# Seven weight pairs from the output projection on, other step orders, and four raw value buffers in a transformer layer on eight cores

## The chip, the cores and the metric

The kernel runs on the 8 cores of one Trainium2 chip, as one program with different data. The time is the device time of the slowest core, in microseconds (us). The cores do not talk to each other: each computes 256 of the 2048 output tokens.

## The reference

One pre-norm transformer layer on x of shape (4, 512, 1024), in float32:

```python
x = x + attention(layernorm(x))      # 32 heads of 32, causal; Wq, Wk, Wv, Wo (1024x1024) with biases
h = layernorm(x)                     # no scale, no shift
# dequantized weights: a 4-bit code per weight picks from its row's table of 16 (lut4);
# tokens whose |h| exceeds 64 use 8-bit codes and tables of 256 (lut8)
w_l[o, i] = lut4[o, code4[o, i]];  w_h[o, i] = lut8[o, code8[o, i]]
x = x + where(norm(h) > 64, h @ w_h.T, h @ w_l.T) + bias
```

## The kernel before

**Data and precision.** Two cores share a batch of 512 tokens: each normalizes all four token tiles of 128, makes keys and values for all of them and queries for its own two (OWN = 2). Every matmul operand of the projections is split into a high part (a rounding to fp32r, on ACT: `split_hi`, line 623 or 628) and a low part (raw minus high, on DVE or POOL: `split_lo`, line 377), and a product is three matmuls: high x high, high x low, low x high. Weights come in 40 chunks of 128 x 1024: 0 and 1 are q and k of head group 0, 2 to 9 the values (V_CHUNK), 10 to 23 q and k of groups 1 to 7, 24 to 31 the output projection (WO_CHUNK), 32 to 39 the last layer (F_CHUNK), whose chunks are not loaded but lie in `ffn_w`.

**Rings.** A chunk's raw values go to one of RAW_RING = 2 buffers `w_raw`; chunk n may be loaded when chunk n - 2 has its low part. Its pair w_hi, w_lo is one of RING = 3; `split_hi(n)` waits until PE has used chunk n - 3 (`w_used`). The last three output chunks have raw places of their own in `late`, which also holds x1 (the residual of both own tiles), bo and fbias spread over 128 partitions, and which lies over xT_hi and part of xT_lo. So `load_late` on SP waits for the last projection (`w_used` 24).

**Order.** There is no dynamic schedule: each engine has its program written out, and waits on semaphores. PE does q and k of group 0, the eight value chunks (24 matmuls of 512 columns each, all eight PSUM banks), q of group 1, the scores of head 0, k of group 1. Then come SLOTS = 37 slots; slot s < 32 handles head s: PE does scores(s+1), the transposes of the maximum (`fill`), half a slot's share of the next projections, `attend` (the product with values) for a pair in even slots, head transposes in odd ones, `scores_turned(s)`, the rest of the share, then an output step if the slot has one, then further transposes. DVE does `maximum(s+1)`, a lookup step, the division of a head pair, further lookup steps, a `split_lo`, the low parts of q and k. POOL does leaves of the lookup, `negative(s+1)`, a `split_lo`. ACT does, in this order: the copy of the maximum into the stack (line 696), high parts of q and k, leaves, `split_hi`, the copy of the value product (pair_out), a group's high part, exp (line 726, probs), copies of turned weights, remaining leaves. Projections end in slot 22. The transposes share one bank, tr_ps, and PE may fill it only when the use before is copied out (`tr_free`), in the order of PLAN.

**The lookup.** The last layer's weights are built by 12 DVE steps for each of 8 output tiles (96 in all: 4 `spread`s, one low bit, 7 selects by copy_predicated) from 8 `leaf` rows, on ACT (j even) or POOL (j odd), and for tile 2 partly on DVE. 34 steps (DQ_BEFORE) come before the slots, then 7 in four slots; `leaves_of_chunk` ties early leaves to the splits of chunks 3, 5, 7, 8 and 10. When a tile is complete, PE transposes it in two halves, one in a slot.

**Output projection and last layer.** `output_step(kt, t)` is six matmuls of 512 columns for chunk 24 + kt and own tile t. Before: tile 1 of chunks 0 to 2 in slots 26, 28, 30, tile 0 of these in slots 32 to 34, then chunks 3 and 4 for both tiles, 5 to 7 for tile 0, the last weight transposes, 5 to 7 for tile 1. Tile 0 is summed in the score banks, tile 1 in q_ps and k_ps. Then on DVE `x1_statistics(t)` (add the residual, bn_stats), on POOL `rstd`, on DVE `x1_normalize(t)`, on PE `turn_x1(t)`, on ACT the high part, on DVE `x1_lo(t)`; and the last layer with the same kind of steps, chunks 32 to 39.

## Time and profile before

| | |
|---|---|
| time, median of 3 runs (lowest, highest) | 324.35 us (322.66, 324.83) |
| the profiled execution: time | 322.99 us |
| its span on the cores | 316.5 to 321.1 us |
| PE busy, page's core | 269.7 us (84%) |
| DVE | 230.9 us (72%) |
| ACT | 165.0 us (51%) |
| POOL | 140.6 us (44%) |
| moved by DMA | 32.42 MB, mean 101 GB/s |

The page is that of core 6; the other views are of core 0, whose span is the same 321.1 us. "Span" is from the first to the last instruction of a core; the time holds 1.9 us more. Busy shares are means over stages with different limits, so they say little; the stages have to be read one by one. PE's matmuls overlap by a part of their length, so their pitch is read from the starts. PEclk is the granted clock of TensorE as a share of its full 2.4 GHz.

### The profile page before, as it was taken

What the parts mean: (1) busy time and instruction counts of PE and PEld (TensorE: products, weight loads), DVE (VectorE), ACT (ScalarE), POOL (GpSimd) and SP (SyncE); (2) the same over time, 40 slices, a digit from 0 to 9 for tenths busy, and PEclk for the clock granted to TensorE, in tenths of its full rate; (3) what the DMA queues carried; (4) which work ended last, traced back from release to release, by engine and by line L of the source; (5) the groups of instructions that cost most, each with busy time, mean ns of one, the idle gap of its engine ahead of it and who ended that gap; (6) DMA issues with size and microseconds to landing.
All of it is one profiled execution on the core that took longest, in us unless ns stands there. A gap on an engine that the chain in (4) does not pass through costs nothing.

```text
span 321.1 us, 4437 instructions; the slowest of 8 cores (316.5 to 321.1 us)
## 1 busy us (share of the span) xinstructions
PE 269.7 (84%) x1593; PEld 211.6 (66%) x1593; DVE 230.9 (72%) x301; ACT 165.0 (51%) x217; POOL 140.6 (44%) x167
## 2 busy tenths in 40 slices
PE   0589999995978999999898998977688796959992
PEld 0578887873867777876677777754466564737871
DVE  3665979956997479876859679967857379396441
ACT  1533673374715587646846858287425671243510
POOL 3563552523326529354566545635647140147000
PEclk9999999998699999999999999998969797787997
DMA  6913463413225437055162551706890000000012
GB/s 196 223 66 133 139 162 117 140 22 109 76 65 134 144 84 196 10 123 166 28 162 91 131 158 45 200 37 147 264 301 27 0 0 2 0 0 0 2 58 80
DMA packets 16386, 32.42 MB, mean 101 GB/s; under 512 B 7652, under 2 KB 7652, under 8 KB 16360
## 3 DMA queue, kind: packets, MB, share of 16 engines
q1 hardware_dynamic: 16360, 32.08, 35.3%
q8 instruction: 15, 0.25, 0.3%
q14 instruction: 11, 0.09, 0.1%
HBM read 21.59 MB, written 1.05 MB: 70 GB/s over the span
## 4 chain that ended last, share of the span: by engine, by line
PE 25%; DVE 13%; POOL 10%; issue 7%; ACT 7%; SPq 4%; DMA 3%; DVEq 0%; POOLq 0%; ACTq 0%
PE score_ps L1229 6%; SPq L421 4%; PE pv_ps L1142 4%; PE k_ps L1093 4%; POOL look L528 3%; POOL max_cols L541 3%; DMA w_raw<-w_chunks 3%; DVE w_lo L377 2%; POOL w_lo L377 2%; PE q_ps L1229 2%; DVE look L816 2%; PE q_ps L1093 2%; DVE row_max L802 2%; PE k_ps L1229 2%; POOL max_cols L543 1%
## 5 line engine op out<-in xcount | busy, mean ns | idle before, releaser
L528 POOL TENSOR_SCALAR look<-low_bit,lut_diff,lut 128x1024 f32<-128x1024 f32 x30 | 49.1, 1642 | 52.8 <-DVE look L816 28.8
L541 POOL TENSOR_SCALAR max_cols<-row_max 128x2 fp32r<-128x2 f32 x32 | 28.2, 880 | 62.6 <-DVE row_max L802 62.6
L816 DVE COPY_PREDICATED look<-masks,look 128x1024 int32<-128x1024 uint16 x32 | 45.0, 1406 | 12.8 <-POOL look L528 9.5
L623 ACT ACTIVATE w_hi<-w_raw 128x1024 fp32r<-128x1024 f32 x29 | 30.6, 1057 | 24.1 <-DMA w_raw<-w_chunks 20.0
L816 DVE COPY_PREDICATED ffn_w<-masks,look 128x1024 int32<-128x1024 uint16 x24 | 38.0, 1581 | 0.6
L726 ACT ACTIVATE probs<-st_ps 128x768 f32<-128x768 f32 x32 | 26.0, 811 | 11.6 <-PE st_ps L1128 11.3
L649 ACT ACTIVATE look<-low_bit,lut,lut_diff 128x1024 f32<-128x1024 f32 x22 | 27.2, 1238 | 8.3 <-DVE ffn_w L816 8.0
L1093 PE MATMUL k_ps<-xT_hi,w_hi 128*128 128x512 f32 (+1 forms) x72 | 28.4, 395 | 1.3 <-POOL w_lo L377 1.3
L829 DVE TENSOR_TENSOR masks<-words,places 128x1024 uint16<-128x1024 uint16 x32 | 28.4, 903 | 0.1
L1142 PE MATMUL pv_ps<-probs,values 128*33 128x256 f32 (+1 forms) x256 | 27.3, 362 | 1.1 <-ACT probs L726 1.1
L377 POOL TENSOR_TENSOR w_lo<-w_raw,w_hi 128x1024 fp32r<-128x1024 f32 x10 | 24.8, 2481 | 7.3 <-ACT w_hi L623 5.4
L377 DVE TENSOR_TENSOR w_lo<-w_raw,w_hi 128x1024 fp32r<-128x1024 f32 x19 | 23.7, 1246 | 5.8 <-ACT w_hi L623 5.8
L1093 PE MATMUL q_ps<-xT_hi,w_hi 128*128 128x256 f32 x64 | 21.9, 343 | 7.0 <-ACT values L685 4.5
L801 DVE TENSOR_REDUCE row_max<-score_ps 128x1 f32<-128x256 f32 x32 | 13.4, 419 | 19.5 <-PE score_ps L1114 19.5
L1093 PE MATMUL k_ps<-xT_hi,w_lo 128*128 128x512 f32 (+1 forms) x72 | 26.6, 370 | 0.0
L1093 PE MATMUL k_ps<-xT_lo,w_hi 128*128 128x512 f32 (+1 forms) x72 | 26.6, 369 | 0.0
L696 ACT ACTIVATE stack<-tr_ps 4x256 fp32r<-4x256 f32 x32 | 12.1, 377 | 25.8 <-PE tr_ps L1155 25.6
L1142 PEld LDWEIGHTS pv_ps<-probs,values 128*33 128x33 f32 x256 | 14.7, 121 | 12.4 <-issue 4.6
L1155 PE MATMUL tr_ps<-identr,max_cols 128*100 128x128 f32 x64 | 12.5, 279 | 12.0 <-POOL max_cols L543 4.1
L802 DVE TENSOR_REDUCE row_max<-score_ps 128x1 f32<-128x512 f32 x32 | 21.8, 682 | 0.0
L1125 PE MATMUL st_ps<-stack 100*128 100x128 f32 (+1 forms) x128 | 21.5, 292 | 0.0
L1093 PE MATMUL q_ps<-xT_lo,w_hi 128*128 128x256 f32 x64 | 20.0, 312 | 0.0
(196 smaller groups left out, 676.1 us busy)
## 6 DMA issues: line engine op xcount, KB each, us to landing
w_raw<-w_chunks SPq DMA_DIRECT2D x29, 512.0 KB, 4.0
stack<-qk_parts SPq DMA_DIRECT2D x96, 96.0 KB, 2.1
ffn_w<-x SPq DMA_DIRECT2D x4, 512.0 KB, 4.6
late<-w_chunks SPq DMA_DIRECT2D x3, 512.0 KB, 12.3
late<-x SPq DMA_DIRECT2D x2, 512.0 KB, 4.2
out<-values SPq DMA_DIRECT2D x4, 256.0 KB, 3.1
words<-qweight SPq DMA_DIRECT2D x8, 64.0 KB, 3.0
late<-bo SPq DMA_DIRECT2D x1, 512.0 KB, 5.7
```

The costliest lines, as they stand in the source:

```text
L377: eng.tensor_tensor(lo, raw, hi, ALU.subtract).then_inc(w_lo_done[by_vector(n)], 1)
L528: pool.tensor_scalar(look_buffer(o, LEAF_TO[j]).bitcast(F32), low_bit[:, :], lut_diff[:, o, j:j + 1], lut[:, o, 2 * j:2 * j + 1], ALU.mult ...
L541: pool.tensor_scalar(hi, row_max[par][:, :], -1.0, None, ALU.mult).then_inc(neg_max_hi, 1)
L623: act.activation(w_hi[n % RING][:, :], raw_chunk(n), ACT.Copy).then_inc(w_hi_done, 1)
L649: act.activation(look_buffer(o, LEAF_TO[j]).bitcast(F32), low_bit[:, :], ACT.Identity, bias=lut[:, o, 2 * j:2 * j + 1], scale=lut_diff[:, ...
L726: act.activation(probs[s % PROBS][:, :], st_ps[:, 0:6 * P], ACT.Exp, scale=SCALE)\
L802: dve.tensor_reduce(row_max[par][:, 1:2], score_ps[:, 512:1024], AXIS.X, ALU.max).then_inc(max_done, 1)
L816: dve.copy_predicated(dst, masks[plane][:, :], src).then_inc(dq_done, 1)
L829: dve.tensor_tensor(masks[plane][:, :].rearrange("p (s h) -> p s h", s=SPAN), halves.unsqueeze(1).to_broadcast([P, SPAN, D // SPAN]), plac ...
L1093: return pe.matmul(proj_bank(n % 2)[:, t0:t1], w[:, kt * P:(kt + 1) * P], xt[:, kt, t0:t1], start=start, stop=(i == STEPS - 1 and t1 == (Q ...
L1142: mm = pe.matmul(pv_ps[rows, q0:QN], values[:, tile, 2 * pair + place, :], probs[(2 * pair + place) % PROBS][:, at:at + QN - q0], start=(i ...
L1229: mm = pe.matmul(banks[OUT_BANKS[2 * t + half]], a[:, kt, tokens], w[:, half * 512:(half + 1) * 512], start=(kt == 0 and part == 0), stop= ...
```

## The change

- The raw values of the value chunks get four buffers of their own (V_RAWS; they lie over attT_hi and attT_lo, which are empty then); all other chunks use the two of `w_raw` by n % 2. The three late raw places go, with their semaphores. SP issues chunks 2 to 5, then 10 and 11, then 6, and later loads in an order that follows from it. From chunk 27 on loads stand behind `load_late` on SP, in slots 24, 26, 28, 30 and behind the loop.
- From chunk 24 on there are seven pairs (PAIRS_LATE): the three of the ring, one over qk_parts, two over xT_hi, one in the stacks; x1T moves from xT_lo to the stacks, and `late` to xT_lo. `split_hi` gets the waits that belong to this. Splits of output chunks now all go by `chunk_of_slot`: 27 to 31 on ACT in slots 26, 28, 30, 32, 34, their low parts one slot later (28 on POOL, the others on DVE).
- The four constant rows of the stacks come by two DMAs from POOL straight from memory, where two ACT copies of 4 x 3072 and an SP load did it.
- 30 lookup steps come before the slots, then two a slot, so the last is in slot 32 instead of 35. The leaves of chunks 8 and 10 move to 9 and 11, and ACT does those of chunk 11 after the fourth of its eight value copies.
- Output steps: tile 0 of chunks 0 to 4 in slots 23, 25, 27, 29, 31; then (0,1) in 32, (5,0) and (1,1) in 33, (2,1) and (6,0) in 35; behind the loop (3,1), (7,0), the last weight transposes, tile 1 of chunks 4 to 7. Tile 0 is summed in q_ps and k_ps, tile 1 in the score banks.
- Last layer: tile 0 of chunks 0 to 4, turn_x1(1), tile 0 of 5 and 6, tile 1 of 0 and 1, tile 0 of 7, tile 1 of 2 to 7. The order of splits and normalization on DVE and ACT follows. POOL adds fbias to the residual only after both tiles' low parts.

```diff
+V_RAWS = 4
-RAW_LAST = F_CHUNK - 3
+PAIRS_LATE = RING + 4
+def raw_home(n):
+    return RAW_RING + (n - V_CHUNK) % V_RAWS if V_CHUNK <= n < V_CHUNK + KT else n % RAW_RING
+def raw_uses(n):
+    return sum(raw_home(i) == raw_home(n) for i in range(n))
...
-DQ_BEFORE = DQ_FIRST * DQ_OPS - 2
+DQ_BEFORE = DQ_FIRST * DQ_OPS - 6
-DQ_FOUR_SLOTS = 7
+DQ_FOUR_SLOTS = 8
+def pair_home(n):
+    return (n - WO_CHUNK) % PAIRS_LATE if n >= WO_CHUNK else n % RING
...
-    if s >= HEADS:
-        return WO_CHUNK + RING + s - HEADS if s < HEADS + RING else None
-    return n if s % 2 == 0 and n < WO_CHUNK + RING else None
+    return n if s % 2 == 0 and n < F_CHUNK else None
...
-    first = {3: (0, 0, 4), 5: (0, 4, 8), 7: (1, 0, 4), 8: (1, 4, 8), 10: (2, 0, 4)}
+    first = {3: (0, 0, 4), 5: (0, 4, 8), 7: (1, 0, 4), 9: (1, 4, 8), 11: (2, 0, 4)}
...
-    return V_CHUNK <= n < SLOT_CHUNK - 2 or n >= WO_CHUNK + RING or n > V_CHUNK and n % 2 == 1
+    return V_CHUNK <= n < SLOT_CHUNK - 2 or n >= WO_CHUNK + RING + 2 or n > V_CHUNK and n % 2 == 1
...
-        base = (nc.sbuf_base + 31) // 32 * 32
-        late = nc.alloc_sbuf_tensor_at("late", [P, (4 + F_CHUNK - RAW_LAST) * D], F32, offset=base)
+        late_base = (nc.sbuf_base + 31) // 32 * 32
+        late = nc.alloc_sbuf_tensor_at("late", [P, 4 * D], F32, offset=late_base)
...
-        w_hi = [sb(f"w_hi{i}", [P, D], F32R) for i in range(RING)]
-        w_lo = [sb(f"w_lo{i}", [P, D], F32R) for i in range(RING)]
+        w_hi = [sb(f"w_hi{i}", [P, D], F32R)[:, :] for i in range(RING)]
+        w_lo = [sb(f"w_lo{i}", [P, D], F32R)[:, :] for i in range(RING)]
+        qk_base = (nc.sbuf_base + 31) // 32 * 32
+        w_parts = nc.alloc_sbuf_tensor_at("w_parts", [P, 2, D], F32R, offset=qk_base)
+        stack_base = (nc.sbuf_base + 31) // 32 * 32
+        w_stack = nc.alloc_sbuf_tensor_at("w_stack", [P, 2, D], F32R, offset=stack_base)
+        x1T = nc.alloc_sbuf_tensor_at("x1T", [P, 2, KT, QN], F32R, offset=stack_base + 2 * D * 4)
+        xT_pairs = [xT_hi[:, 2 * i:2 * i + 2, :].rearrange("p k t -> p (k t)") for i in range(4)]
+        w_hi += [w_parts[:, 0], xT_pairs[0], xT_pairs[2], w_stack[:, 0]]
+        w_lo += [w_parts[:, 1], xT_pairs[1], xT_pairs[3], w_stack[:, 1]]
+        att_base = (nc.sbuf_base + 31) // 32 * 32
+        early = nc.alloc_sbuf_tensor_at("early", [P, V_RAWS, D], F32, offset=att_base)
+        raws = [w[:, :] for w in w_raw] + [early[:, i] for i in range(V_RAWS)]
...
-        x1T = xT_lo[:, :, :].rearrange("p (part k) (two t) -> p part (k two) t", part=2, two=2)
...
-        OUT_BANKS = (0, 1, 4, 5)
+        OUT_BANKS = (4, 5, 0, 1)
...
-        rows_loaded = sem("rows_loaded")
-        w_loaded = [sem(f"w_loaded{i}") for i in range(RAW_RING)]
-        w_last_loaded = [sem(f"w_last_loaded{i}") for i in range(F_CHUNK - RAW_LAST)]
+        w_loaded = [sem(f"w_loaded{i}") for i in range(RAW_RING + V_RAWS)]
...
-            if n < RAW_LAST:
-                return w_raw[n % RAW_RING][:, :]
-            return late[:, (4 + n - RAW_LAST) * D:(5 + n - RAW_LAST) * D]
+            return raws[raw_home(n)]
...
-            hi, lo = w_hi[n % RING][:, :].bitcast(F32), w_lo[n % RING][:, :]
+            hi, lo = w_hi[pair_home(n)].bitcast(F32), w_lo[pair_home(n)]
...
-                if n >= RAW_RING:
-                    wait_low(sp, n - RAW_RING)
-                sp.dma_start(w_raw[n % RAW_RING][:, :], w_chunks[n]).then_inc(w_loaded[n % RAW_RING], 16)
+                if raw_uses(n):
+                    wait_low(sp, max(i for i in range(n) if raw_home(i) == raw_home(n)))
+                sp.dma_start(raw_chunk(n), w_chunks[n]).then_inc(w_loaded[raw_home(n)], 16)
...
-                for n in range(RAW_LAST, F_CHUNK):
-                    sp.dma_start(raw_chunk(n), w_chunks[n]).then_inc(w_last_loaded[n - RAW_LAST], 16)
...
-            sp.dma_start(probs[0][0:ROWS - ROW_MASK, :], rows).then_inc(rows_loaded, 16)
-            for n in range(2, 6):
+            for n in range(V_CHUNK, V_CHUNK + V_RAWS):
+            for n in range(V_CHUNK + KT, V_CHUNK + KT + RAW_RING):
+                load_w(n)
+            load_w(V_CHUNK + V_RAWS)
-            load_w(6)
-            for n in range(7, QK_CHUNK + 2):
+            for n in range(V_CHUNK + V_RAWS + 1, V_CHUNK + 2 * V_RAWS):
-            for n in range(QK_CHUNK + 2, QK_CHUNK + 5):
-                load_w(n)
+            load_w(QK_CHUNK + 4)
-                if s % 2 == 0 and n < WO_CHUNK + RING:
+                if s % 2 == 0:
...
-            for n in range(WO_CHUNK + RING, RAW_LAST):
-                load_w(n)
+            load_w(F_CHUNK - 1)
...
+            for i in range(2):
+                pool.dma_start(stack_of[i][ROW_MASK:ROWS, :, :],
+                               rows.unsqueeze(1).to_broadcast([ROWS - ROW_MASK, GH, QN + SEQ])).then_inc(rows_set, 16)
...
+            pool.wait_ge(x_lo_done, 2 * (TILES + OWN))
...
-                if n >= RING:
+                if n >= WO_CHUNK + PAIRS_LATE:
+                    act.wait_ge(w_used, n - PAIRS_LATE + 1)
+                elif n == WO_CHUNK + RING:
+                    for pair in range(2):
+                        act.wait_ge(stacked[pair], GROUPS * 6 * 16)
+                elif n in (WO_CHUNK + RING + 1, WO_CHUNK + RING + 2):
+                    act.wait_ge(w_used, WO_CHUNK)
+                elif n == WO_CHUNK + RING + 3:
+                    act.wait_ge(st_done, (GROUPS - 1) * GH)
+                elif n >= RING:
-                    if n < RAW_LAST:
-                        act.wait_ge(w_loaded[n % RAW_RING], (n // RAW_RING + 1) * 16)
-                    else:
-                        act.wait_ge(w_last_loaded[n - RAW_LAST], 16)
-                    act.activation(w_hi[n % RING][:, :], raw_chunk(n), ACT.Copy).then_inc(w_hi_done, 1)
+                    act.wait_ge(w_loaded[raw_home(n)], (raw_uses(n) + 1) * 16)
+                    act.activation(w_hi[pair_home(n)], raw_chunk(n), ACT.Copy).then_inc(w_hi_done, 1)
-                    act.activation(w_hi[n % RING][:, :].rearrange("p (o i) -> p o i", i=P),
+                    act.activation(w_hi[pair_home(n)].rearrange("p (o i) -> p o i", i=P),
...
-                if n in (6, 9):
-                    act.wait_ge(rows_loaded, 16)
-                    act.activation(stack_of[n % 2][ROW_MASK:ROWS, :, :],
-                                   probs[0][0:ROWS - ROW_MASK, :].unsqueeze(1)
-                                   .to_broadcast([ROWS - ROW_MASK, GH, QN + SEQ]), ACT.Copy).then_inc(rows_set, 1)
-                    if leaf_engine(o, j) == BY_SCALAR:
+                    if leaf_engine(o, j) == BY_SCALAR and n < QK_CHUNK + 3:
+                if b == EVACUATE[TILES]:
+                    for o, j in leaves_of_chunk(QK_CHUNK + 3):
+                        if leaf_engine(o, j) == BY_SCALAR:
+                            leaf(o, j)
...
-            for n in range(WO_CHUNK + 2 * RING, F_CHUNK):
-                split_hi(n)
-            for n in range(F_CHUNK, F_CHUNK + RING):
-                split_hi(n)
-            for t in range(OWN):
+            def x1_hi(t):
+            for n in range(F_CHUNK, F_CHUNK + 5):
+                split_hi(n)
+            x1_hi(0)
+            for n in range(F_CHUNK + 5, F_CHUNK + 7):
+                split_hi(n)
+            x1_hi(1)
-            for n in range(F_CHUNK + RING, CHUNKS):
-                split_hi(n)
+            split_hi(F_CHUNK + 7)
...
-            for n in range(WO_CHUNK + 2 * RING, F_CHUNK):
-                if by_vector(n):
-                    split_lo(dve, n)
...
+            split_lo(dve, F_CHUNK + 1)
+            split_lo(dve, F_CHUNK + 2)
+            x1_lo(0)
-            x1_lo(0)
-            split_lo(dve, F_CHUNK + 1)
+            split_lo(dve, F_CHUNK + 3)
+            split_lo(dve, F_CHUNK + 4)
-            split_lo(dve, F_CHUNK + 2)
+            split_lo(dve, F_CHUNK + 5)
-            split_lo(dve, F_CHUNK + RING)
+            split_lo(dve, F_CHUNK + 6)
-            split_lo(dve, F_CHUNK + RING + 1)
-            split_lo(dve, F_CHUNK + RING + 2)
+            split_lo(dve, F_CHUNK + 7)
-            split_lo(dve, F_CHUNK + RING + 3)
-            split_lo(dve, F_CHUNK + RING + 4)
...
-                return w_hi[n % RING], w_lo[n % RING]
+                return w_hi[pair_home(n)], w_lo[pair_home(n)]
...
-                w = ((w_hi, w_hi, w_lo)[part])[qk_chunk(n) % RING]
+                w = ((w_hi, w_hi, w_lo)[part])[pair_home(qk_chunk(n))]
...
-                    pe.wait_ge(rows_set, 2)
+                    pe.wait_ge(rows_set, 2 * 16)
...
-                    if kt == 0 and t == OUT_BANKS[2] // 2:
+                    if kt == 0 and t == OUT_BANKS[0] // 2:
...
-                if t == (OWN - 1 if kt < RING else 0):
+                if t == 0:
-                    if t == OWN - 1:
+                    if t == 0:
-                if t == (0 if kt < RING else OWN - 1):
+                if t == OWN - 1:
-            early = {HEADS - 2 * (RING - kt): (kt, OWN - 1) for kt in range(RING)}
-            early.update({HEADS + kt: (kt, 0) for kt in range(RING)})
+            early = {HEADS - 9: [(0, 0)], HEADS - 7: [(1, 0)], HEADS - 5: [(2, 0)], HEADS - 3: [(3, 0)],
+                     HEADS - 1: [(4, 0)], HEADS: [(0, 1)], HEADS + 1: [(5, 0), (1, 1)],
+                     HEADS + 3: [(2, 1), (6, 0)], HEADS + 4: [(3, 1)]}
...
-                if s in early:
-                    output_step(*early[s])
+                if s < HEADS + 4:
+                    for step in early.get(s, []):
+                        output_step(*step)
-            ahead = range(KT - RING, KT)
-            for kt, t in ([(kt, t) for kt in range(RING, KT - RING) for t in range(OWN)]
-                          + [(kt, t) for t in range(OWN) for kt in ahead]):
-                if (kt, t) == (ahead[0], OWN - 1):
-                    for s in (SLOTS, SLOTS + 1):
-                        for use in fills_of_slot[s]:
-                            fill(*use)
-                output_step(kt, t)
+            output_step(3, 1)
+            output_step(7, 0)
+            for s in (SLOTS, SLOTS + 1):
+                for use in fills_of_slot[s]:
+                    fill(*use)
+            for kt in range(4, KT):
+                output_step(kt, 1)
...
-            turn_x1(0)
-            for t in range(OWN):
-                pe.wait_ge(x_lo_done, 2 * (TILES + t + 1))
-                for kt in range(RING):
-                    if (kt, t) == (RING - 1, 0):
-                        turn_x1(1)
-                    mm = token_layer(F_CHUNK, kt, t, x1T_hi, x1T_lo, None)
-                    if t == OWN - 1:
-                        mm.then_inc(w_used, 1)
-            for kt, t in ([(kt, t) for kt in range(RING, KT - RING) for t in range(OWN)]
-                          + [(kt, t) for t in range(OWN) for kt in ahead]):
+            def last_step(kt, t):
-                if (kt, t) == (RING + 1, OWN - 1):
+            turn_x1(0)
+            pe.wait_ge(x_lo_done, 2 * (TILES + 1))
+            for kt in range(KT - 3):
+                last_step(kt, 0)
+            turn_x1(1)
+            last_step(KT - 3, 0)
+            last_step(KT - 2, 0)
+            pe.wait_ge(x_lo_done, 2 * (TILES + OWN))
+            last_step(0, 1)
+            last_step(1, 1)
+            last_step(KT - 1, 0)
+            for kt in range(2, KT):
+                last_step(kt, 1)
+                if kt == 3:
```

## Rows read from the trace of the kernel before

**Rows 1.** Stretches of core 0: busy by engine (instructions), PEclk, DMA share, GB/s
```profile
28.00:77.50 49.50, 49.01 (x225) 39.34 (x223) 39.19 (x36) 24.44 (x19) 17.61 (x12) 1.00 0.39 115
...
99.30:216.00 116.70, 107.90 (x793) 85.12 (x791) 89.02 (x131) 73.50 (x107) 66.24 (x68) 1.00 0.43 117
216.00:254.50 38.50, 29.21 (x198) 20.78 (x198) 28.21 (x41) 22.34 (x34) 20.59 (x21) 0.87 0.55 155
```

**Rows 2.** Timeline of PE, core 0: start, us, what, [idle before it <-releaser]
```profile
82.16 0.55 PE L1093 MATMUL q_ps<-xT_hi,w_hi 128*128 128x256 f32 x1 [4.51 <-ACT values L685]
...
97.17 0.39 PE L1155 MATMUL tr_ps<-identr,max_cols 128*100 128x128 f32 x2 [0.83 <-POOL max_cols L543]
```

**Rows 3.** Timeline of ACT, core 0, ahead of the value copies
```profile
78.22 1.24 ACT L649 ACTIVATE ffn_w<-low_bit,lut,lut_diff 128x1024 f32<-128x1024 f32 x1 [6.80 <-DVE low_bit L838]
...
81.44 0.57 ACT L685 ACTIVATE values<-q_ps 128x512 f32<-128x512 f32 x1
```

**Rows 4.** PE writing q_ps alone, by stretch: PE busy (x), PEclk, DMA
```profile
82.00:87.40 5.40, 5.24 (x24) 0.50 0.39 73
94.10:95.60 1.50, 1.41 (x12) 1.00 0.00 0
```

**Rows 5.** DVE groups, 99.3 to 216: busy us, mean ns | idle, releaser
```profile
L816 DVE COPY_PREDICATED look<-masks,look 128x1024 int32<-128x1024 uint16 x13 | 17.5, 1346 | 6.4 <-POOL look L528 4.9 <-ACT look L649 1.1 <-issue 0.2
...
L829 DVE TENSOR_TENSOR masks<-words,places 128x1024 uint16<-128x1024 uint16 x15 | 14.6, 981 | 0.1
L801 DVE TENSOR_REDUCE row_max<-score_ps 128x1 f32<-128x256 f32 x23 | 9.7, 420 | 16.8 <-PE score_ps L1114 16.8
```

**Rows 6.** Timeline of DVE, core 0, a vector leaf
```profile
85.51 0.81 DVE L821 TENSOR_SCALAR look<-low_bit,lut_diff,lut 128x1024 f32<-128x1024 f32 x1
```

**Rows 7.** Timeline of SP's queue, core 0, end of the projections
```profile
218.42 8.21 SPq L421 DMA_DIRECT2D stack<-qk_parts  x12
...
228.25 0.43 SPq L431 DMA_DIRECT2D late<-fbias  x1
228.73 1.76 SPq L433 DMA_DIRECT2D late<-w_chunks  x3
```

**Rows 8.** DMA issues of core 0: KB each, median us to landing
```profile
w_raw<-w_chunks SPq DMA_DIRECT2D x29, 512.0 KB, 4.2
...
late<-w_chunks SPq DMA_DIRECT2D x3, 512.0 KB, 13.8
...
late<-fbias SPq DMA_DIRECT2D x1, 512.0 KB, 12.0
```

**Rows 9.** DMA issues of core 1
```profile
late<-fbias SPq DMA_DIRECT2D x1, 512.0 KB, 8.6
```

**Rows 10.** Timeline of ACT, core 0, in slots 26 to 31
```profile
225.67 0.38 ACT L696 ACTIVATE stack<-tr_ps 4x256 fp32r<-4x256 f32 x1 [0.51 <-PE tr_ps L1155]
...
228.76 0.81 ACT L726 ACTIVATE probs<-st_ps 128x768 f32<-128x768 f32 x1 [0.34 <-PE st_ps L1128]
...
253.71 0.81 ACT L726 ACTIVATE probs<-st_ps 128x768 f32<-128x768 f32 x1
```

**Rows 11.** Line 1229 alone (steps), one stretch: PE busy (x), PEclk, DMA
```profile
279.20:283.60 4.40, 4.37 (x18) 1.00 0.00 0
```

**Rows 12.** Timeline of PE, core 0, the end
```profile
271.41 0.48 PE L1229 MATMUL score_ps<-w_hi,attT_hi 128*128 128x512 f32 x1 [1.91 <-DVE w_lo L377]
...
288.65 0.58 PE L1229 MATMUL score_ps<-w_hi,xT_lo 128*128 128x512 f32 x1 [2.73 <-DVE xT_lo L982]
...
315.06 0.40 PE L1229 MATMUL k_ps<-w_hi,xT_lo 128*128 128x512 f32 x1
```

**Rows 13.** Timeline of DVE, core 0, the end
```profile
277.81 1.29 DVE L968 TENSOR_TENSOR late<-score_ps,late 128x512 f32<-128x512 f32 x2 [2.69 <-PE score_ps L1229]
...
283.60 1.18 DVE L780 TENSOR_SCALAR look<-late,ln_mv,ln_rs 128x1024 f32<-128x1024 f32 x1 [0.36 <-POOL ln_rs L523]
...
290.39 3.22 DVE L780 TENSOR_SCALAR look<-late,ln_mv,ln_rs 128x1024 f32<-128x1024 f32 x1 [0.63 <-POOL ln_rs L523]
```

## The prediction

> **What bounds the kernel now.** I read the cores first (316.5 to 321.1 us; everything below is core 0, at 321.1), then a table of stretches, then PE's, ACT's and DVE's timelines wherever PE was idle, last SP's issues and their landings. The reader is to see three regimes [rows 1]. From 28 to 77.5 PE is busy 49.0 of 49.5 us: PE-bound. From 99.3 to 216 (slots 0 to 22, with the projections mixed in) PE is busy 107.9 of 116.7, so waits cost at most 8.8 there. From 216 (slot 23 on) PE has only the heads left, 29.2 of 38.5 at a granted clock of 0.87: the chain scores, maximum, negated maximum, transposes, ACT's stack copy, turned scores, exp sets the pace. Behind it the output projection, the normalization and the last layer follow one another. Between the first two regimes lies a hole: PE waits 4.51 us for ACT's first value copy [rows 2], because ACT had sat 6.80 us at a leaf that needs DVE's low bits and copied values only after it [rows 3].
>
> **The change, part by part.** The sum is made against the profiled execution: span 321.1, time 322.99. The median of 324.35 is 1.4 above it.
>
> *Ahead of the heads.* The two ACT leaves move behind the fourth value copy, chunk 11 is split before the copies. The last value matmul ends at 82.16 - 4.51 = 77.65. One copy (0.57) and two handovers later, at 78.4, PE restarts: 3.8 earlier. Its 24 q matmuls took 5.24 at half clock after the hole; 12 at full clock take 1.41 [rows 4], 24 take 2.8. Gone with the hole: another 2.4. So the first scores come 6.1 earlier. Then 24 k matmuls as before, and beside them POOL's split of chunk 12, the first maximum and its negation; I get the first maximum's transposes at 89.7 instead of 97.17 [rows 2], 7.5 earlier. Slot 0 then waits for chunk 14, whose buffer is free when chunk 12 is split (87.6) and whose load takes 4.2 [rows 8]: 1.0 back. I take 6.5 gained. Bounds: 3.8 (if PE stays slow) and 8. The two row copies that go from ACT, and the four raw value buffers, lie beside the PE-bound matmuls: 0. The two POOL DMAs that take their place are an operation that the trace of POOL doesn't show; POOL waits some 5 us at that point for the first statistics, which hides them. If it doesn't, they cost about two issues of SP (12 took 8.21 [rows 7]) on the start's chain: bounds 0 and 1.4; I take 0.
>
> *Lookup work in slots 0 to 22.* Four fewer lookup steps precede the heads, so four vector leaves and more steps fall into the slots: 46 instead of 40 steps in slots 0 to 22. Selects are 1.35, spreads 0.98 [rows 5], a vector leaf 0.81 [rows 6]: 6 x 1.2 + 4 x 0.8 = 10.4 us of DVE. The cover is DVE's own waits for scores, 16.8 [rows 5]; without it the cost would be 10.4. Bounds 0 and 10.4; the cover is the larger, so I take 0.8. Slot 23 is reached 5.7 earlier.
>
> *A load moved past a queue.* This decides. Chunk 27's raw values used to be wanted at slot 32. Now ACT splits it in slot 26, ahead of that slot's value-product copy and exp. SP still issues in its own order: 12 stack DMAs of the last group (218.42 to 226.63), x1 twice, bo, fbias (228.25), and only then, under slot 24, chunk 27. That is exactly the place of the first late chunk of before [rows 7]. fbias lands at 228.25 + 12.0 = 240.25; the three chunks behind it landed 13.8 after their issues in the median [rows 8], some 1.5 apart: chunk 27 lands at about 241.8. ACT will want it from about 226, after its stack copy at 225.67 [rows 10]: it stands 15 us. Queued behind it are the value-product copy, exp of slot 26 and the stack copy of slot 27; PE waits for these from slot 27's head transposes on, DVE for PE. Split (1.06), product copy and handovers put exp of slot 26 at 243.6 instead of 228.76 [rows 10]: 14.8. A select in place of a spread in slot 23 delays the last stack DMAs by 0.5: 15.3 lost. Bounds: 11.5 (core 1's fbias landed after 8.6 [rows 9]) and 16.5. Chunk 28 lands 1.5 later, chunks 29 to 31 are loaded well before their splits.
>
> The Trainium skill (DMA: Bandwidth & Descriptors, Anatomy of one DMA) fits one DMA as about 2.0 us plus its bytes at 436 GB/s. As an estimate from that page, five queued loads take 8 us, chunk 27 lands at 234.7 and the sum comes out 7 us lower; the 12.0 of the fourth load speaks against it.
>
> *Slots 27 to 31.* From exp of 26 to exp of 31 it took 253.71 - 228.76 = 24.95 [rows 10]. I walked the queues in order, with exp of 26 at 0. Scores 28 and the maximum of 27 are ready, so exp of 27 is at 3.0. Output step, weights' transposes and copy, maximum, ACT's split of 28, product and group copies: exp of 28 at 9.5. Weights' copy and two leaves on ACT (1.24 each): exp of 29 at 14.1. A leaf, the split of 29, the product copy: exp of 30 at 19.7. A leaf, head transposes, turned scores: exp of 31 at 22.2. Gain 2.7; bounds 0 and 4.5.
>
> *The end.* An output step is six matmuls, 18 in 4.37 [rows 11]: 1.4. Between exp of 31 and the start of the first residual addition (277.81 [rows 13]) stood 24.1 us: three steps in the slots and seven behind them, with waits for the splits of chunks 29 to 31 (the longest 1.91 [rows 12]). Now it is (4,0), attend and seven more steps up to (7,0), with their inputs split by then but for about 1.2 us of waits: 14.6. Gain 9.5. From there, normalize starts 5.8 later as before [rows 13], 0.8 more for two splits ahead of it; with transposes, ACT's and DVE's halves the last layer starts 10.7 after the addition, as before (288.65 [rows 12]). Tile 1's chain now lies under seven steps of tile 0. But I see three new waits on PE: 1.7 ahead of the first step (before 2.73), 2 for chunk 38 (its low half is behind x1_lo(1) on DVE), 1.3 for chunk 39 (its pair is free only after step (0,1)); twice about 1.5 at half clock behind them. POOL's residual additions move behind x1_lo(1), so the second normalize takes 1.2 instead of 3.2 [rows 13]; that is in it. From addition to last matmul: 39.9 instead of 315.46 - 277.81 = 37.7 [rows 12]. Lost 2.2; net gain 7.3, bounds 4 and 11. The outputs behind it stay.
>
> Sum: -5.7 + 15.3 - 2.7 - 7.3 = -0.4. Span 320.7, time 322.6, against the median 323.9; I round it to 323.5.
>
> **The rivals.**
> A (forecast, 0.38): the stall in slot 26 eats the gains ahead of and behind it. 319 to 327.
> B (0.34): the queue ahead of chunk 27 moves faster, so ACT stands 7 us or less. For it: core 1's 8.6. Against: core 0 is one of the slowest, and the slowest counts. 323.5 - 7 = 316.5; wholly hidden, 323.5 - 14 = 309.5. The page's rate above is this case.
> C (0.24), slower: the stall is whole and the slots after it don't catch up, because PE restarts at half clock and DVE has the splits of 27 and 29 ahead of each next maximum. Five slots of 5.5 instead of 4.4: +5.5, time 329. It decides from 0.8 us a slot on. Against: before, slots 27 and 28 were slowed by leaves that now lie earlier.
> D (0.04): nothing moves by over 2 us. The hole of 4.51 speaks against it.
>
> **How the numbers follow.** The range reaches from B's middle to beyond C: 313 to 330, with about 0.1 outside at each end. 1% is about what a measurement of this kernel can tell from no change. Faster by over 1% (under 321.1): B and a little of A, 0.36. Within 1%: the rest of A, D and B's edge, 0.38. Slower (over 327.6): C and a little of A, 0.26.
>
> **What would show it.** First maximum's transposes near 90, exp of slot 23 near 210. One ACT wait of over 10 us for a w_raw DMA in slot 26, with PE idle. 22 us from there to exp of 31, 14.6 from that to the residual addition. Three short PE waits in the last layer; normalize 1.2 both times. I am wrong if chunk 27 has landed when ACT asks for it, or if PE's waits for DVE grow in slots 0 to 22.

## The result and the profile after

The changed kernel is slower. A ratio is the time over that of the kernel before on the same chip, with its 95% interval. Some executions fall into a slower state, with a lower granted clock on one die, and no ratio counts them.

| | before | after |
|---|---|---|
| time on the same chip, median (lowest, highest) | 323.5 us (322.16, 324.83) | 331.34 us (330.16, 332.42) |
| ratio | | 1.0215 [1.0166, 1.0263] |
| spans of the cores, profiled execution | 316.5 to 321.1 us | 318.4 to 330.0 us |
| PE busy, page's core | 269.7 us (84%) | 265.7 us (81%) |
| DVE, ACT, POOL | 230.9, 165.0, 140.6 us | 230.7, 158.6, 149.2 us |

Over the whole execution PE and DVE are no busier than before, so the time lost is mostly waits. I cut each core's execution at the same events: the start of the second token tile's statistics on DVE, of exp in slots 0, 3, 21, 23, 24, 25, 26 and 31, and of the first residual addition, all read from the timelines. Every stage below is the median of the eight cores, in us. The lines below "after" are runs of the next section.

| | stats | exp 0 | 0-3 | 3-21 | 21-23 | 23-24 | 24-25 | 25-26 | 26-31 | 31-add | add-end | span |
|---|---|---|---|---|---|---|---|---|---|---|---|---|
| before | 7.2 | 98.6 | 14.7 | 90.5 | 10.8 | 5.7 | 2.6 | 4.7 | 24.7 | 23.7 | 43.5 | 319.4 |
| after | 9.3 | 92.9 | 16.7 | 95.0 | 12.0 | 9.5 | 3.1 | 12.4 | 23.6 | 16.2 | 44.4 | 325.0 |
| r0 | 8.8 | 91.9 | 16.7 | 95.3 | 12.0 | 9.4 | 3.1 | 12.3 | 23.7 | 16.2 | 44.2 | 325.5 |
| e1 | 8.7 | 91.7 | 16.7 | 95.5 | 12.0 | 9.4 | 3.1 | 5.2 | 27.9 | 16.2 | 44.3 | 321.7 |
| e2 | 7.5 | 90.3 | 16.7 | 96.0 | 12.2 | 9.4 | 3.1 | 13.5 | 23.8 | 16.2 | 43.5 | 325.3 |
| e3 | 9.4 | 98.9 | 14.0 | 89.5 | 10.5 | 11.3 | 2.6 | 11.7 | 22.1 | 21.6 | 45.3 | 327.8 |
| e4 | 9.4 | 92.4 | 16.6 | 96.7 | 12.0 | 4.1 | 3.8 | 14.9 | 23.6 | 16.2 | 43.6 | 325.0 |
| e5 | 8.3 | 91.8 | 16.7 | 95.5 | 12.2 | 9.3 | 3.2 | 3.9 | 29.1 | 20.1 | 43.8 | 326.1 |
| e6 | 7.2 | 90.7 | 16.7 | 95.0 | 12.1 | 4.8 | 3.8 | 7.3 | 24.4 | 18.9 | 44.2 | 317.8 |
| e7 | 7.3 | 90.6 | 15.0 | 94.3 | 10.3 | 5.7 | 2.8 | 8.1 | 22.5 | 19.6 | 45.2 | 314.6 |
| e8 | 9.4 | 93.0 | 14.9 | 94.4 | 10.6 | 11.3 | 2.8 | 12.5 | 22.0 | 17.1 | 43.5 | 322.2 |
| b1 | 7.4 | 98.6 | 14.1 | 90.2 | 10.4 | 5.7 | 2.6 | 4.4 | 24.6 | 24.1 | 43.9 | 318.4 |
| b2 | 7.2 | 96.3 | 17.1 | 95.8 | 12.0 | 4.1 | 4.0 | 5.9 | 22.7 | 20.2 | 43.9 | 322.7 |

The stall that the prediction speaks of is there. First ACT's timeline in slot 26, on the page's core 6:

```profile
233.21 0.38 ACT L726 ACTIVATE stack<-tr_ps 4x256 fp32r<-4x256 f32 x1 [0.94 <-PE tr_ps L1182]
245.08 1.06 ACT L654 ACTIVATE w_parts<-w_raw 128x1024 fp32r<-128x1024 f32 x1 [11.50 <-DMA w_raw<-w_chunks]
246.16 0.38 ACT L744 ACTIVATE pair_out<-pv_ps 128x256 f32<-128x256 f32 x1
246.44 0.81 ACT L756 ACTIVATE probs<-st_ps 128x768 f32<-128x768 f32 x1
```

and the queue of SP on that core, which answers to [rows 7]:

```profile
220.91 8.56 SPq L441 DMA_DIRECT2D stack<-qk_parts  x12
229.51 1.06 SPq L449 DMA_DIRECT2D late<-x  x2
230.62 0.43 SPq L450 DMA_DIRECT2D late<-bo  x1
231.09 0.62 SPq L451 DMA_DIRECT2D late<-fbias  x1
231.75 45.70 SPq L425 DMA_DIRECT2D w_raw<-w_chunks  x5
```

with the landings that answer to [rows 8]:

```profile
w_raw<-w_chunks SPq DMA_DIRECT2D x24, 512.0 KB, 4.6
...
late<-bo SPq DMA_DIRECT2D x1, 512.0 KB, 9.0
late<-fbias SPq DMA_DIRECT2D x1, 512.0 KB, 12.2
```

fbias lands at 231.09 + 12.2 = 243.3 and ACT starts on chunk 27 at 245.08, after standing 11.50 us. The cores differ: fbias took 7.4 to 12.2 us, and ACT stood 5.8, 5.8 and 6.2 us on cores 0, 1 and 5, 7.8 on core 4 and 10.2 to 11.5 on the other four.

PE's and DVE's timelines around it (same core, lines with a wait) show two more waits, which the prediction had not counted:

```profile
220.98 0.76 PE L1256 MATMUL q_ps<-w_hi,attT_hi 128*128 128x512 f32 x1 [3.09 <-issue]
...
238.58 0.55 PE L1138 MATMUL score_ps<-stack 98*128 98x256 f32 x1 [3.25 <-DVE row_max L833]
```

```profile
236.24 1.29 DVE L847 COPY_PREDICATED look<-masks,look 128x1024 int32<-128x1024 uint16 x1 [3.51 <-POOL look L545]
```

The first is output step (0,0) in slot 23. The profile names no releaser for it; its code waits for all low parts of q and k (`qk_lo_done`, 2 * GROUPS), and DVE makes the last of them at the end of that slot (220.13 + 0.75 = 220.88 on this core; PE goes on at 220.98). Exp 23 to exp 24 grew from 5.7 to 9.5. The second is a lookup select that waits for its POOL leaf, with the next maximum queued behind it on DVE. PE waits 3.24 to 3.27 us for that maximum on all eight cores; here this lies within ACT's 11.50 us.

For slots 0 to 22, which the prediction had taken as covered, the stretch of core 0 from exp 0 to exp 23 (columns as in [rows 1]):

```profile
93.10:219.80 126.70, 112.40 (x794) 89.23 (x793) 100.24 (x140) 76.98 (x111) 65.61 (x68) 0.96 0.40 107
```

and its DVE groups, against [rows 5]:

```profile
L847 DVE COPY_PREDICATED look<-masks,look 128x1024 int32<-128x1024 uint16 x16 | 23.4, 1464 | 6.1 <-POOL look L545 6.0
...
L860 DVE TENSOR_TENSOR masks<-words,places 128x1024 uint16<-128x1024 uint16 x16 | 12.9, 823 | 0.0
L832 DVE TENSOR_REDUCE row_max<-score_ps 128x1 f32<-128x256 f32 x23 | 9.7, 423 | 11.8 <-PE score_ps L1141 11.8
L869 DVE TENSOR_SCALAR low_bit<-masks 128x1024 f32<-128x1024 uint16 x4 | 6.2, 1548 | 0.0
```

DVE is busy 100.24 us instead of 89.02, 11.2 more, close to the 10.4 of the prediction. But of its waits for scores, 16.8 us before, 11.8 are still there, and all its idle time went only from 116.7 - 89.0 = 27.7 to 126.7 - 100.2 = 26.5. So the stretch grew by 11.2 - 1.2 = 10.0 us on this core.

Counted on PE, the 10.0 us are 4.5 of slower matmuls (107.9 to 112.4 us busy) and 5.5 of waits (8.8 to 14.3). The waits of PE that grew most in this stretch are those for the maximum and its negation (us in total, times, longest), before and after:

```profile
PE tr_ps L1155 <- POOL max_cols L543: 1.7, 2, 0.8
...
PE score_ps L1111 <- DVE row_max L802: 0.2, 1, 0.2
```

```profile
PE tr_ps L1182 <- POOL max_cols L560: 4.6, 4, 1.9
...
PE score_ps L1138 <- DVE row_max L833: 2.2, 2, 1.1
```

### The profile page after: what moved, and what is told of

Its sections match the earlier page's. It is cut to its first block, busy times and chain, and to the rows that moved or that the text cites. A ratio compares the mean times of both kernels' runs of the same rounds, so it can differ in the third digit from the quotient of the medians.

```text
span 330.0 us, 4437 instructions; the slowest of 8 cores (318.4 to 330.0 us)
## 1 busy us (share of the span) xinstructions
PE 265.7 (81%) x1593; PEld 210.3 (64%) x1593; DVE 230.7 (70%) x300; ACT 158.6 (48%) x215; POOL 149.2 (45%) x170
## 4 chain that ended last, share of the span: by engine, by line
PE 25%; DVE 24%; POOL 14%; DMA 11%; issue 10%; ACT 8%; SPq 8%; DVEq 0%; ACTq 0%; POOLq 0%
DMA w_raw<-w_chunks 9%; SPq L441 7%; PE k_ps L1120 6%; DVE look L847 5%; POOL look L545 4%; PE score_ps L1256 4%; DVE ffn_w L847 3%; DVE w_lo L397 3%; DVE masks L860 3%; DMA ffn_w<-x 2%; POOL max_cols L558 2%; PE q_ps L1256 2%; PE q_ps L1120 2%; PE k_ps L1256 2%; PE pv_ps L1169 2%
## 5 line engine op out<-in xcount | busy, mean ns | idle before, releaser
L545 POOL TENSOR_SCALAR look<-low_bit,lut_diff,lut 128x1024 f32<-128x1024 f32 x30 | 51.6, 1723 | 42.9 <-DVE low_bit L869 31.0
L847 DVE COPY_PREDICATED ffn_w<-masks,look 128x1024 int32<-128x1024 uint16 x24 | 39.4, 1642 | 0.6
L654 ACT ACTIVATE w_hi<-w_raw 128x1024 fp32r<-128x1024 f32 x20 | 21.2, 1059 | 28.3 <-DMA w_raw<-w_chunks 24.5
L756 ACT ACTIVATE probs<-st_ps 128x768 f32<-128x768 f32 x32 | 25.9, 810 | 10.6 <-PE st_ps L1155 10.2
L1120 PE MATMUL k_ps<-xT_hi,w_hi 128*128 128x512 f32 (+1 forms) x72 | 29.1, 404 | 1.3 <-POOL w_lo L397 1.3
L726 ACT ACTIVATE stack<-tr_ps 4x256 fp32r<-4x256 f32 x32 | 12.1, 377 | 32.8 <-PE tr_ps L1182 32.5
L1120 PE MATMUL k_ps<-xT_hi,w_lo 128*128 128x512 f32 (+1 forms) x72 | 27.4, 381 | 0.0
L832 DVE TENSOR_REDUCE row_max<-score_ps 128x1 f32<-128x256 f32 x32 | 13.3, 417 | 19.2 <-PE score_ps L1141 19.2
L860 DVE TENSOR_TENSOR masks<-words,places 128x1024 uint16<-128x1024 uint16 x32 | 26.0, 829 | 0.0
L1169 PE MATMUL pv_ps<-probs,values 128*33 128x256 f32 (+1 forms) x256 | 24.3, 333 | 0.0
L1182 PE MATMUL tr_ps<-identr,max_cols 128*100 128x128 f32 x64 | 12.7, 282 | 14.4 <-POOL max_cols L560 6.8
L1120 PE MATMUL q_ps<-xT_hi,w_hi 128*128 128x256 f32 x64 | 20.9, 326 | 2.2 <-DVE xT_lo L817 1.4
L1182 PEld LDWEIGHTS tr_ps<-identr,max_cols 128*100 128x100 f32 x64 | 8.7, 177 | 18.1 <-ACT ffn_w L687 7.3
L1169 PEld LDWEIGHTS pv_ps<-probs,values 128*33 128x33 f32 x256 | 13.5, 112 | 10.1 <-issue 2.7
L1120 PE MATMUL q_ps<-xT_lo,w_hi 128*128 128x256 f32 x64 | 18.8, 293 | 0.0
```

The source lines that it names most:

```text
L545: pool.tensor_scalar(look_buffer(o, LEAF_TO[j]).bitcast(F32), low_bit[:, :], lut_diff[:, o, j:j + 1], lut[:, o, 2 * j:2 * j + 1], ALU.mult ...
L756: act.activation(probs[s % PROBS][:, :], st_ps[:, 0:6 * P], ACT.Exp, scale=SCALE)\
L847: dve.copy_predicated(dst, masks[plane][:, :], src).then_inc(dq_done, 1)
L860: dve.tensor_tensor(masks[plane][:, :].rearrange("p (s h) -> p s h", s=SPAN), halves.unsqueeze(1).to_broadcast([P, SPAN, D // SPAN]), plac ...
L1120: return pe.matmul(proj_bank(n % 2)[:, t0:t1], w[:, kt * P:(kt + 1) * P], xt[:, kt, t0:t1], start=start, stop=(i == STEPS - 1 and t1 == (Q ...
L1169: mm = pe.matmul(pv_ps[rows, q0:QN], values[:, tile, 2 * pair + place, :], probs[(2 * pair + place) % PROBS][:, at:at + QN - q0], start=(i ...
```

## The experiments

Each run is one edit of the changed kernel (e) or of the kernel before (b), unless it says otherwise.

### The load queue

**e1**: chunk 27 is loaded ahead of x1, bo and fbias.

```diff
-                if s % 2 == 0:
+                if s % 2 == 0 and n != WO_CHUNK + RING:
                     load_w(n)
...
                 if s == slot_of_step(2 * GROUPS * STEPS - 1) + 1:
+                    load_w(WO_CHUNK + RING)
                     load_late()
```

> The changed kernel with one edit: SP issues chunk 27's load ahead of x1, bo and fbias instead of behind them. Theory Q (the load queue is what slot 26 waits for): ACT's wait of 11.5 us for it falls under 2 us, exp of 25 to exp of 26 goes from 15.0 back to about 5, the time falls by 8 to 11 us (331 to about 322). Rival D (DVE and POOL hold these slots, the DMA only shows as the last of the waits): the wait moves to DVE or POOL and the time falls by under 3 us.

Measured: ratio 1.0089 [1.0054, 1.0125]. The split of chunk 27 on core 6 waits for nothing,

```profile
230.53 1.06 ACT L655 ACTIVATE w_parts<-w_raw 128x1024 fp32r<-128x1024 f32 x1
```

exp 25 to 26 is back at 5.2, but exp 26 to 31 grows from 23.6 to 27.9. The second wait has come out from under the stall. It is 3.2 to 3.3 us on six of the eight cores and 1.9 on two, core 6 among them; PE and DVE, core 6:

```profile
234.34 0.35 PE L1139 MATMUL score_ps<-stack 98*128 98x256 f32 x1 [1.94 <-DVE row_max L834]
236.91 0.36 PE L1183 MATMUL tr_ps<-identr,max_cols 128*100 128x128 f32 x2 [1.84 <-POOL max_cols L561]
```

```profile
231.99 1.30 DVE L848 COPY_PREDICATED look<-masks,look 128x1024 int32<-128x1024 uint16 x1 [3.52 <-POOL look L546]
```

So the stall's place and cause are confirmed, and its removal is worth 3.3 us of span (325.0 to 321.7) where the stage alone shows 7.2. Of the two theories each was half right: the wait went and the stage came back as theory Q said, but the time fell by some 4 us and not by 8 to 11, since DVE and POOL hold slot 27, as rival D said.

**e5**: chunk 27 first, then x1; bo in slot 26 and fbias in slot 28, one by one, between the later chunks; POOL adds bo to x1 in slots 32 and 34.

```diff
+                    load_w(WO_CHUNK + RING)
+                    load_x1()
+                if s == 26:
+                    load_row(bo_all, bo)
+                if s == 28:
+                    load_row(fb_all, fbias)
...
-                if HEADS - 2 * OWN <= s < HEADS and s % 2 == 0:
+                if HEADS <= s < HEADS + 2 * OWN and s % 2 == 0:
```

> The changed kernel with the late loads spread over the slots: chunk 27, then x1, in slot 23; chunk 28 and bo in 26; chunk 29 and fbias in 28; POOL adds bo in slots 32 and 34 instead of 28 and 30. With chunk 27 alone ahead of x1, exp of 25 to 26 fell from 12.4 to 5.2, but exp of 26 to 31 grew from 23.6 to 27.9, because scores 28 waited 3.3 us for a maximum that lay behind a select and its POOL leaf. Theory P (under the load stall lies a second limit, DVE and POOL in slots 26 to 31; the stall only hid it): 26 to 31 stays at 26.5 to 28 with the adds gone from POOL, time 325 to 327, as with chunk 27 alone. Rival A (POOL's two adds of 2.4 us and later loads made that growth): 26 to 31 falls to 23 to 24, time 321 to 323.

Measured: 1.0195 [1.0158, 1.0233], against 1.0196 [1.0148, 1.0243] for the changed kernel in the same batch (r0). Exp 25 to 26 is down to 3.9, but 26 to 31 is 29.1 and 31 to the addition 20.1: all of it is given back. In slots 26 to 31 a part of that is the wait for DVE's maximum, bare as in e1 (core 6):

```profile
236.69 0.36 PE L1144 MATMUL score_ps<-stack 98*128 98x256 f32 x1 [3.26 <-DVE row_max L839]
```

Behind exp of slot 31 it is this run's own edit. POOL's two additions of bo, moved there, run beside a select and a split of DVE, which take 3.45 and 3.40 us instead of 1.36 and 1.22 in the changed kernel. POOL and DVE of core 6:

```profile
264.21 5.76 POOL L630 TENSOR_TENSOR late<-late 128x1024 f32<-128x1024 f32 x2
```

```profile
264.33 3.45 DVE L853 COPY_PREDICATED look<-masks,look 128x1024 int32<-128x1024 uint16 x1 [1.01 <-POOL look L551]
267.65 3.40 DVE L397 TENSOR_TENSOR xT_hi<-w_raw,xT_hi 128x1024 fp32r<-128x1024 f32 x1
```

These 4.3 us match the growth of exp 31 to the addition, from 16.2 to 20.1, which e1, with the additions in their old slots, does not have. The last load waits for that split's buffer. So both theories missed: 26 to 31 came out longer than theory P said, and the time gained nothing. That a stall removed is not time gained is e1's finding; e5's zero is in part the price of its own additions.

**r0**: the changed kernel itself, again.

> The changed kernel as it is, beside the others on the same chip: the reference for what each of them gives back. 2.2% above before, as measured; every theory expects the same.

Measured: 1.0196 [1.0148, 1.0243]. Its stages repeat those of the first trace within 1.1 us.

### The start

**e2**: POOL issues the two row DMAs later, ahead of its copy of the identity, instead of ahead of its first wait for statistics.

```diff
-            for i in range(2):
-                pool.dma_start(stack_of[i][ROW_MASK:ROWS, :, :],
-                               rows.unsqueeze(1).to_broadcast([ROWS - ROW_MASK, GH, QN + SEQ])).then_inc(rows_set, 16)
...
+            for i in range(2):
+                pool.dma_start(stack_of[i][ROW_MASK:ROWS, :, :],
+                               rows.unsqueeze(1).to_broadcast([ROWS - ROW_MASK, GH, QN + SEQ])).then_inc(rows_set, 16)
             pool.tensor_copy(identb[:, :], ident[:, :]).then_inc(consts, 1)
```

> The changed kernel with POOL's two row DMAs issued after the split of chunk 1 instead of before the first statistics. Theory S (the row DMAs hold back the second token tile): the second tile's statistics start at 7.6 instead of about 10.2 on most cores, the value chunks start 2 us earlier and the time falls by 1.5 to 2.5 us. Rival N (the later start is noise of the memory at the start): no shift of the start, under 0.5 us.

Measured: 1.0151 [1.0071, 1.0230]. DVE's statistics of the first two token tiles on core 0, before, after and in e2:

```profile
5.96 1.28 DVE L774 BATCH_NORM_STATS2 ln_bn<-ffn_w 128x6 f32<-128x512 f32 x2 [5.96 <-DMA ffn_w<-x]
7.60 1.29 DVE L774 BATCH_NORM_STATS2 ln_bn<-ffn_w 128x6 f32<-128x512 f32 x2
```

```profile
6.00 1.29 DVE L805 BATCH_NORM_STATS2 ln_bn<-ffn_w 128x6 f32<-128x512 f32 x2 [6.00 <-DMA ffn_w<-x]
10.17 1.29 DVE L805 BATCH_NORM_STATS2 ln_bn<-ffn_w 128x6 f32<-128x512 f32 x2 [2.64 <-DMA ffn_w<-x]
```

```profile
6.10 1.28 DVE L805 BATCH_NORM_STATS2 ln_bn<-ffn_w 128x6 f32<-128x512 f32 x2 [6.10 <-DMA ffn_w<-x]
7.74 1.29 DVE L805 BATCH_NORM_STATS2 ln_bn<-ffn_w 128x6 f32<-128x512 f32 x2
```

The second tile's statistics came 2.6 us late on core 0, with two DMAs of 48 KB in flight; on cores 1 and 2 of the same execution they were not late (6.45 and 6.87). Exp of slot 0 is 2.6 earlier in e2 than after (1.6 earlier than in r0). The span does not show it: slots 3 to 22 take 1.2 us more (96.0 and 12.2) and the stall 1.1 more (13.5 instead of 12.4), for which no run shows a cause. The gain in time, some 0.4%, lies inside the intervals.

### The output step in slot 23

**e4**: step (0,0) goes to slot 24, where the last low part is long made.

```diff
-            early = {HEADS - 9: [(0, 0)], HEADS - 7: [(1, 0)], HEADS - 5: [(2, 0)], HEADS - 3: [(3, 0)],
+            early = {HEADS - 8: [(0, 0)], HEADS - 7: [(1, 0)], HEADS - 5: [(2, 0)], HEADS - 3: [(3, 0)],
```

> The changed kernel with the first output step in slot 24 instead of 23. In slot 23 PE stands 3.1 us ahead of it, for the low part of the last k, which DVE makes at that slot's end. Theory E (that wait delays the next scores and so the chain): exp of 23 to exp of 24 falls from 9.3 to about 6 and the time by 2 to 4 us. Rival H (the stall of slot 26, counted from the loads and not from the slots, swallows it): exp of 24 comes 3 us earlier but exp of 26 does not, and the time stays within 1 us.

Measured: 1.0171 [1.0096, 1.0247]. Exp 23 to 24 is 4.1 instead of 9.5, 24 to 25 0.7 more, and the stall 2.4 more, since the load's time does not move with PE. Summed over the stages, exp of slot 26 stands at 240.4 us in e4 and at 240.8 in r0. Theory E had the stage right and the time wrong; rival H holds. The landing of chunk 27 is an end that PE's step does not move, ahead of which this gain vanishes.

### The lookup schedule and the hole

**e3**: the schedule of before, 34 steps ahead of the slots and 7 in four.

```diff
-DQ_BEFORE = DQ_FIRST * DQ_OPS - 6
+DQ_BEFORE = DQ_FIRST * DQ_OPS - 2
-DQ_FOUR_SLOTS = 8
+DQ_FOUR_SLOTS = 7
```

> The changed kernel with the lookup schedule of before: 34 steps ahead of the slots, then 7 in four slots. Theory L (the denser lookups slow slots 0 to 22): exp of 0 to exp of 21, 111.9 us with the change and 104.6 before, falls to 105 to 107; exp of 0 comes some 3 us later, as the four vector leaves and selects lie ahead of it again; net 1 to 4 us less. Rival W (other work than the lookups made the slots longer, for instance loads that come late): exp of 0 to 21 stays over 110 and the time is the same or up to 3 us more.

Measured: 1.0250 [1.0175, 1.0326]. Slots 0 to 22 go back to 14.0, 89.5 and 10.5, the pace of before. Theory L is right on the slots and wrong on the net, which is a loss: exp of slot 0 is 6.0 us later and not 3 (again at 98.9), and exp 31 to the addition 5.4 longer. So the gain of the hole is gone with four lookup steps, though ACT's order is the changed one. From exp 0 to exp 23 core 0 has the numbers of [rows 1] again, PE 107.72 us busy at full clock and DVE 87.44:

```profile
99.60:214.50 114.90, 107.72 (x792) 84.98 (x791) 87.44 (x130) 73.84 (x108) 65.25 (x68) 1.00 0.43 116
```

The vanished gain couples two edits that the prediction had priced apart, so two runs of the kernel before took them one at a time.

**b1**: only the hole. ACT does its leaves of chunk 10 behind the fourth value copy.

```diff
-                    if leaf_engine(o, j) == BY_SCALAR:
+                    if leaf_engine(o, j) == BY_SCALAR and n < QK_CHUNK + 2:
                         leaf(o, j)
...
             for b in EVACUATE:
+                if b == EVACUATE[TILES]:
+                    for o, j in leaves_of_chunk(QK_CHUNK + 2):
+                        if leaf_engine(o, j) == BY_SCALAR:
+                            leaf(o, j)
```

> The kernel before with one edit: ACT does its two leaves of chunk 10 behind the fourth value copy instead of ahead of the first. Theory 1 (the hole is ACT's order alone): exp of slot 0, 98.6 in the median of the cores, comes 6 to 7.5 us earlier and the slots keep their pace, so the time falls by 6, ratio 0.98. Theory 2 (behind the hole stands DVE with its 34 lookup steps, as the run with 34 steps and the changed order shows, where exp of slot 0 stood at 98.9): exp of slot 0 at most 2 us earlier, ratio 0.993 to 1.0; then the hole is only worth its 7.5 together with fewer lookup steps ahead of the heads.

Measured: 0.9956 [0.9912, 1.0001]. PE restarts without the hole on core 0,

```profile
77.34 0.36 PE L1097 MATMUL q_ps<-xT_hi,w_hi 128*128 128x256 f32 x1 [0.78 <-ACT values L689]
```

yet exp of slot 0 stands at 98.6, as before. The stretch between, same core:

```profile
76.00:98.00 22.00, 15.97 (x91) 13.71 (x90) 21.63 (x23) 11.32 (x17) 10.83 (x6) 0.84 0.29 87
```

DVE is busy 21.63 of 22.0 us there: with 34 steps it is the bound behind the hole. The trace of the kernel before has this too, 16.97 of 17.3 us behind its hole, on core 0:

```profile
82.00:99.30 17.30, 15.90 (x87) 14.03 (x88) 16.97 (x19) 8.67 (x14) 5.29 (x3) 0.84 0.27 71
```

After, with 30 steps, the stretch from the restart of PE to exp of slot 0 reads

```profile
79.70:93.00 13.30, 13.30 (x89) 11.73 (x90) 8.80 (x12) 10.55 (x15) 7.76 (x6) 1.00 0.36 105
```

PE busy all of 13.3 us, DVE 8.8. Theory 2 holds.

**b2**: only the lookup schedule of the change, in the kernel before (e3's diff, the other way round).

> The kernel before with the change's lookup schedule alone: 30 steps ahead of the slots instead of 34, then 8 in four slots instead of 7. Theory of the prediction (DVE's waits of 16.8 us for scores cover it): exp of slot 0 to exp of slot 23, 116.1 in the median, grows by 0.8 or less. Theory from the runs of the change (steps come on the path of a slot one by one): it grows by 6 to 8; exp of slot 0 stays at 98 because the hole is still there; the end gains at most 2 us from the weights that are turned earlier; ratio 1.015 to 1.02.

Measured: 1.0094 [1.0060, 1.0128], with exp 0 to exp 23 at 125.0 instead of 116.2 us, 8.8 more, and nothing else of the change in it. On core 0:

```profile
96.20:221.30 125.10, 113.74 (x803) 89.96 (x801) 100.21 (x141) 77.04 (x111) 66.88 (x68) 0.96 0.41 109
```

The growth in slots 0 to 22 is the schedule's. What I had not expected: exp of slot 0 came 2.3 earlier although the hole stayed, and exp 26 to the addition gained 5.5, so the time rose by only 0.9%, under the expected 1.5 to 2%.

**e8**: 32 steps ahead, 15 in eight slots.

```diff
-DQ_BEFORE = DQ_FIRST * DQ_OPS - 6
+DQ_BEFORE = DQ_FIRST * DQ_OPS - 4
-DQ_FOUR_SLOTS = 8
+DQ_EIGHT_SLOTS = 15
...
-    return min(DQ_BEFORE + DQ_FOUR_SLOTS * (s + 1) // 4, OTILES * DQ_OPS)
+    return min(DQ_BEFORE + DQ_EIGHT_SLOTS * (s + 1) // 8, OTILES * DQ_OPS)
```

> The changed kernel with one edit: 32 lookup steps ahead of the slots and 15 in eight slots, instead of 30 and 8 in four. If the load stall of slot 26 is a fixed point in time, set by SP's queue, the 2 to 4 us gained in slots 0 to 23 make it partly longer; but SP's queue itself starts from the last projection in slot 22, so the stall moves with the slots and the gain stays: time 3 us less than the changed kernel, ratio to before 1.010. Rival: the stall or the last lookup steps behind slot 30 give it back, ratio 1.017 or more.

Measured: 1.0068 [1.0023, 1.0113]; r0 stood at 1.0196 in another batch. Exp 0 to 3 and 21 to 23 gain 1.8 and 1.4, the wait of slot 23 takes 1.8 back (11.3), and the stall stays at 12.5, since the last projection, which starts SP's queue, moves with the slots. The span is 3.3 us below r0's.

With e3 and r0 this makes a series in the changed kernel. The schedules put 40, 43 and 46 lookup steps into slots 0 to 22, and exp 0 to exp 23 takes 114.0, 119.9 and 124.0 us: both halves of the added steps cost time, where a cover of 16.8 us would have hidden the first. And with 32 steps ahead of the slots exp of slot 0 is still early (93.0), with 34 it is not (98.9).

### Together

**e6**: e5's edit with those of e2 and e4, no line of its own.

> The spread loads together with the first output step in slot 24 and the row DMAs behind the start. If the three costs lie one behind the other, they add: 7 (loads) + 3 to 5 (step) + 2 (start) us less than the changed kernel, 331 to 318 or 320, below before by 1%. If DVE is the limit of slots 23 to 31 all the same, the step gives under 1 us more and the time is 323 or above.

Measured: 1.0034 [1.0004, 1.0063], median 324.66 us. That is 1.6% below the changed kernel, some 5 us: the three costs do not add to the 12 to 14 expected. The span falls from e5's 326.1 to 317.8, but the profiled execution is the fastest of ten, 1.8 us under their median. The time above 323 is the rival's, but its reason, that the step gives under 1 us, does not fit: e5 alone gained nothing, so the step and the row DMAs give these 5 us together, and the start is only 1.1 earlier (7.2 instead of 8.3). The moved additions on POOL cost this run 18.9 instead of 16.2 us behind exp of slot 31.

**e7**: e6 with the lines of e8.

> The run before with the lookups between the two schedules: 32 steps ahead of the slots, then 15 in eight slots, so the last is in slot 34. The old schedule made slots 0 to 23 9 us shorter, but exp of 0 came 6 later and the end of tile 0's projection 5.5 later. If lookup work only moves between stretches in each of which DVE is the limit, this is within 1 us of the run before. If the slots' PE waits grow faster than the work (queueing), the middle schedule gains 2 to 3 us over it.

Measured: 0.9891 [0.9854, 0.9927], median 319.94 us: 1.1% below the kernel before and 3.0% below the changed one. Against e6 the middle schedule gains 1.4%, more than either theory gave it.

**e9**: e7, but with x1, bo and fbias in one group right behind chunk 27 and POOL's additions in slots 28 and 30, as in e1.

> The combination of 32 and 15 lookup steps, later row DMAs and the first output step in slot 24, but with x1, bo and fbias all loaded in one group right behind chunk 27, instead of spread over slots 26 to 30. From the run with only chunk 27 ahead: exp 25 to 26 5.2, exp 26 to 31 26 to 28, exp 31 to the first residual addition 16.2, together 47.5 to 49.3, against 50.2 with the loads spread. So the time is the same as or up to 2 us less than with them spread, ratio to before 0.983 to 0.989. Rival: chunk 28 stands behind the four loads and ACT waits for it in slot 28 for 3 us or more: ratio 0.995.

Measured: 0.9860 [0.9796, 0.9924], the same as e7 within the intervals: as expected, and no case for either place of the loads. I leave its stages out; the ratio is what this run gives.

## Why the prediction was wrong

Forecast 323.5 us, measured 331.34. From exp 0 on, the terms against the trace, core by core in the median (positive is time lost):

| step | predicted | measured | shown by |
|---|---|---|---|
| start, row DMAs | 0 (0 to 1.4) | +2.1 | e2 |
| hole, up to exp 0, behind the start | -6.5 | -7.8 | start to exp 0: 91.4 before, 83.6 after |
| slots 0 to 22, lookups | +0.8 (0 to 10.4) | +7.6 | b2, e3 |
| exp 23 to 25: step (0,0) | none | +4.3 | e4 |
| stall in slot 26 | +15.3 | +7.7 | e1 |
| exp 26 to 31 | -2.7 | -1.1 | |
| exp 31 to the addition | -9.5 | -7.5 | |
| addition to end | +2.2 | +0.9 | |
| sum | -0.4 | +6.2 (median span: +5.6) | |

The difference of the sums is 6.6 us, and the lookups alone are 6.8 of it. The other terms miss by 1.3 to 7.6 us, either way, and cancel, which is luck. The prediction named this outcome among its signs of being wrong, that PE's waits for DVE grow in slots 0 to 22, and they did.

- **The hole: right in size, wrong in what it hangs on.** PE restarted with a wait of 0.78 and stayed at full clock. But b1 and e3 show that the gain is there only with fewer lookup steps ahead of the heads. I had priced the two apart and left DVE out of this stretch: ACT's order alone moves exp of slot 0 by nothing (b1, ratio 0.9956, not clear of 1), fewer steps alone move it by 2.3 us (b2), both together by 7.8 behind the start. The size came out near by luck.
- **"The cover is the larger, so I take 0.8": the step that failed most.** The work was sized right (10.4, measured 11.2). The cover, 16.8 us of waits for scores, was a sum over 23 slots, and I set it against another sum. The waits for scores fell by 5.0, but other waits of DVE grew, and 11.2 us more work took 1.2 us from its idle time. A step of 1.2 us lands in one slot, ahead of the next maximum, and the waits in other slots stay: PE's waits for the maximum and its negation went from 1.9 to 6.8 us. With the chain slower, PE's granted clock went from 1.00 to 0.96 and its 794 matmuls took 112.4 us instead of 107.9 for 793. The measured value, 7.6, is nearer to the bound of 10.4, which I kept only for the range, than to 0.8.
- **A wait not seen: `qk_lo_done` at the step in slot 23.** It stands in the code shown, in `output_step`. Exp 23 to 24 grew by 3.7 us, and e4 gets 5.4 back there. In the sum it changes nothing, since the load behind it lands no later for it: it is a part of the stall's 15.3.
- **The stall: right in kind, right in size on the slow cores only.** On core 6 the landing of fbias (12.2 us after its issue) and the place of chunk 27 behind it came as worked out. From exp of slot 23 to that of slot 26 it took 246.44 - 219.03 = 27.4 us on the slowest core, 14.7 more than the 12.7 of before's core 0, against 15.3 predicted; in the median of the cores 12.0 more, which is inside the bounds (11.5 to 16.5). But on cores 0, 1, 4 and 5 it is 8.7 to 10.7 more, below the lower bound: fbias took 7.4 to 9.3 us there, on core 0, where I had read 12.0, only 7.6. On three of these ACT stood under 7 us, as rival B had it. ACT's own wait is shorter, since slots 23 and 24 took 4.3 of it. By the estimate from the Trainium skill (DMA: Bandwidth & Descriptors, Anatomy of one DMA), whose fit is for DMAs issued by GpSimd, the five queued loads take 8 us; the traces decide against it, since ACT got chunk 27 between 10.5 us (cores 0 and 1) and 15.6 us (core 6) after the first of the five issues, with eight cores loading.
- **The price of the stall was not its length.** e1 takes it away and gets 3.3 us, because a select that waits for POOL's leaf holds the next maximum in slot 27 anyway. Rival B with the stall wholly hidden would have given 14 us by my working; this is a limit that it did not see.
- **Slots 26 to 31 and the end: right in kind.** Exp 26 to 31 gained 1.1 of 2.7, exp 31 to the addition 7.5 of 9.5. The three new waits of PE in the last layer are there on core 0, 1.57, 1.10 and 1.27 us, against 1.7, 2 and 1.3:

```profile
292.00 0.50 PE L1256 MATMUL q_ps<-w_hi,x1T 128*128 128x512 f32 x1 [1.57 <-DVE x1T L1009]
...
303.51 0.50 PE L1256 MATMUL q_ps<-w_hi,x1T 128*128 128x512 f32 x1 [1.10 <-DVE w_lo L397]
...
309.20 0.50 PE L1256 MATMUL q_ps<-w_hi,x1T 128*128 128x512 f32 x1 [1.27 <-DVE w_lo L397]
```

Rival C ended on the right side for the wrong reason: it put the loss behind the stall, in slots 27 to 31, and it lay in slots 0 to 23. Its 329 was nearer than the forecast by accident.

The slowest core after (330.0) is 5.0 us behind the median, before 1.7; on it exp 21 to 23 took 14.2 and 25 to 26 15.0, together 4.8 more than the median, so the spread sits there. Why that core's loads come late was not tried. Open too is how the 4.5 us of slower matmuls and the 5.5 us of waits in slots 0 to 22 hang together. The granted clock is 1.00 with the old schedule in both kernels (before and e3) and 0.96 with the new one in both (b2 and after), so both come with the schedule; no run holds the clock and changes the waits.

## What to carry to other kernels

Idle time of an engine is a cover only slot by slot: put each added step into its slot and look at the wait that stands there, since 27.7 us of idle time hid 1.2 of 11.2 us of work. When a step moves ahead in one engine's order, list every semaphore that it waits for and where each is raised, on all engines. A stall whose end is set by a queue swallows what is gained between the queue's start and that end (e4), but not what is gained ahead of the queue's start (e8). It also covers waits beneath it, so its removal is worth more together with what lies next: 1.1% in e1, 3.0% in e7 with three other edits. And look where moved work lands: e5 gained nothing in part because its additions on POOL ran beside DVE's steps.

## What the runs showed of the hardware

- **Few bytes, a late load.** Two DMAs of 48 KB into 4 partitions each, issued by POOL at 2.2 us, took 5.9 us to land on core 6 and 7.6 on core 0. Beside them a 512 KB load of another queue came late: the second tile's statistics stand at 9.3 us in the median of the cores, 8.8 in r0, against 7.2 before and 7.5 with the two DMAs issued later (e2). The prediction had counted only their issue. The Trainium skill (DMA: Bandwidth & Descriptors, Why a DMA increments its semaphore by 16 and not by 1) says that a DMA is spread over the largest number of engines, up to 16, that divides the slowest dimension of both sides; by that rule, as an estimate, it is four here. The late load is in keeping with that; no row here shows the engines one by one.
- **The price of a DVE step depends on POOL.** A low-bit step takes 0.68 us, but two of the four in slots 0 to 22 took 2.90 and 1.92 after on core 0, and 1.9 to 2.9 on every core; their mean went from 686 to 1548 ns, 3.5 of the 11.2 us added. POOL's and DVE's timelines of core 0 at the first:

```profile
140.54 2.38 POOL L397 TENSOR_TENSOR w_lo<-w_raw,w_hi 128x1024 fp32r<-128x1024 f32 x1
```

```profile
140.57 2.90 DVE L869 TENSOR_SCALAR low_bit<-masks 128x1024 f32<-128x1024 uint16 x1
```

It lasts through the whole of POOL's split beside it and 0.5 us more. Before, the same step stood at 142.28, ahead of POOL's split at 143.27, and took 0.68. The new schedule moved these steps beside POOL's splits; for the spreads it went the other way, their mean fell from 981 to 823 ns. In e5 POOL's additions made a select and a split of DVE last 3.45 and 3.40 us instead of 1.36 and 1.22. The Trainium skill (GPSIMD Engine Reference, Specifications) has POOL's SBUF interfaces shared with VectorE, with contention for DVE instructions in a two-port mode or with two inputs from SBUF. The split in e5, which has two, agrees; in which mode the low-bit step ran, no row shows.
- **The clock.** In slots 0 to 22 of core 0 the granted clock was 1.00 before and in e3, and 0.96 after and in b2, with the same matmuls and more PE waits between them.
